# Eighteen more stages of unread products on TensorE ahead of two gram products

## The edit

Ten more times between 88.98 and 96.65 in FILLS_B, which lie between kv and gram of batch 0, and eight more between 125.06 and 128.94, which lie right before gram of batch 1. Each is one more `fill` stage, of three products. The other lists stay as they are.

```diff
         FILLS_B = (-909090910, -818181820, -727272730, -636363640, -545454550, -454545459, -363636369, -272727279, -181818189, -90909099.1, -8, 40.6,
-                   41.1, 88.125, 106.625, 112.625, 119.5, 124.5, 130.875, 144.625, 149.8125, 153.125, 156.4375, 160.16667, 160.58333, 161.25, 187.25,
-                   217)
+                   41.1, 88.125, 88.9772727, 89.8295455, 90.6818182, 91.5340909, 92.3863636, 93.2386364, 94.0909091, 94.9431818, 95.7954545,
+                   96.6477273, 106.625, 112.625, 119.5, 124.5, 125.055556, 125.611111, 126.166667, 126.722222, 127.277778, 127.833333, 128.388889,
+                   128.944444, 130.875, 144.625, 149.8125, 153.125, 156.4375, 160.16667, 160.58333, 161.25, 187.25, 217)
```

## The computation

```python
qkv = einsum('bnc,oc->bno', layernorm(h), W_qkv) + b_qkv   # 16 heads of 4 channels
k, v = _layernorm(k, kln_w, kln_b), _layernorm(v, vln_w, vln_b)
kv  = einsum('bhnd,bhne->bhde', k, v) / HW                 # the gram product
out = einsum('bhnd,bhde->bhne', q, kv)
h  += gelu((out + x) @ W_proj.T + b_proj) + x              # x = layernorm(h)
h  += experts(layernorm(h))                                # the best 2 of 8, all 8 computed
```

## Baseline

| | |
|---|---|
| time, median of 3 runs | 791.94 us (790.62 to 796.68) |
| profiled execution | 796.31 us, span 794.2 us |
| granted TensorE clock, mean | 0.95 of full speed |
| busy: TensorE, VectorE, ScalarE, GpSimd | 710.0, 615.5, 452.0, 436.3 us |
| TensorE busy from 450 to 500 us, granted clock | 47.90 of 50 us, 1.00 |
| VectorE busy from 450 to 500 us | 45.35 of 50 us |
| fill products before | 132, median 379 ns |

### Its profile

The page is one execution under the profiler, slowest core; times in us unless marked ns, Lnnn a source line. Parts: engine busy times, 40 slices in busy tenths (PEclk is TensorE's granted clock), DMA queues, the critical chain, the costliest instruction groups (busy, mean ns, idle before and its releaser), DMA issues. The chain is left out here.

```text
span 794.2 us, 15813 instructions
## 1 busy us (share of the span) xinstructions
PE 710.0 (89%) x4619; PEld 481.1 (61%) x4619; DVE 615.5 (77%) x2308; ACT 452.0 (57%) x956; POOL 436.3 (55%) x470
## 2 busy tenths in 40 slices
PE   3699999998997799995689999999999999999994
PEld 1477776676764457663346666666666666666672
DVE  4568989999889546577789998999999899775421
ACT  2266656565552056660356776666777666677552
POOL 4654327776566700236757877777787774323321
PEclk9599999999999799996599999999999999999998
DMA  7930000000000013321032122333321222333020
GB/s 215 331 120 14 11 12 19 20 22 11 4 5 4 5 40 88 96 76 25 7 63 61 35 44 57 66 66 67 66 54 24 64 60 65 66 66 65 14 60 14
DMA packets 60976, 43.69 MB, mean 55 GB/s; under 512 B 29100, under 2 KB 56252, under 8 KB 60636
## 3 DMA queue, kind: packets, MB, share of 16 engines
q1 hardware_dynamic: 51820, 36.35, 18.3%
q0 software_dynamic: 7200, 4.17, 2.6%
q10 hardware_dynamic: 1872, 2.18, 0.9%
HBM read 31.66 MB, written 13.47 MB: 57 GB/s over the span
## 5 line engine op out<-in xcount | busy, mean ns | idle before, releaser
L787 ACT ACTIVATE scratch<-psum,fb 128x512 f32<-128x512 f32 (+2 forms) x288 | 171.9, 666 | 55.4 <-PE psum L1213 41.5
L700 PE MATMUL psum<-scratch,w_fw 128*64 128x256 f32 (+2 forms) x1152 | 136.5, 376 | 1.6 <-DVE prob L1050 0.8
L569 POOL DMA_INDIRECT uu<-expert_out,slot_i x80 | 85.7, 1071 | 89.8 <-DMA expert_out<-X 69.4
L610 POOL TENSOR_TENSOR prob<-prob,scratch 128x256 f32<-128x256 f32 (+2 forms) x126 | 80.8, 642 | 94.2 <-DVE scratch L1050 91.0
L1151 POOL DMA_INDIRECT slots_buf<-xt,slot_i x80 | 81.5, 1018 | 50.5 <-issue 32.5
L700 PEld LDWEIGHTS psum<-scratch,w_fw 128*64 128x64 f32 x1152 | 78.6, 136 | 41.6 <-issue 11.4
L1137 POOL DMA_INDIRECT emb<-in_table,w_ids x64 | 63.3, 989 | 58.7 <-DVE stats L1579 36.0
L1212 PE MATMUL psum<-kh,fw_hi 128*128 128x512 f32 x176 | 77.4, 440 | 3.7 <-ACT scratch L787 3.7
L1477 ACT ACTIVATE prob<-psum 128x292 f32<-128x292 f32 (+1 forms) x160 | 55.2, 397 | 40.8 <-PE psum L1279 40.5
L1050 DVE SCALAR_TENSOR_TENSOR scratch<-psum,w_fb,X 128x256 f32<-128x256 f32 (+1 forms) x119 | 53.8, 459 | 25.6 <-PE psum L700 25.1
L1213 PE MATMUL psum<-kh,fw_lo 128*128 128x512 f32 x176 | 69.5, 395 | 0.0
(11 more groups left out here) (272 smaller groups left out, 1642.3 us busy)
## 6 DMA issues: line engine op xcount, KB each, us to landing
X<-share_buf SPq DMA_DIRECT2D x32, 512.0 KB
slots_buf<-zeros SPq DMA_DIRECT2D x8, 352.0 KB, 5.4
expert_out<-zeros SPq DMA_DIRECT2D x8, 352.0 KB, 4.3
out<-H SPq DMA_DIRECT2D x16, 128.0 KB
X<-in_patches ACTq DMA_DIRECT2D x3, 576.0 KB, 8.0
slots_buf<-xt,slot_i POOLq DMA_INDIRECT x80, 2.2
uu<-expert_out,slot_i POOLq DMA_INDIRECT x80, 2.5
emb<-in_table,w_ids POOLq DMA_INDIRECT x64, 2.5
```

The costliest lines, as they stand in the source:

```text
L569: pool.indirect_dma_start(yg[b % 2][0:rows, s, :], None, expert_out, bass.IndirectOffsetOnAxis(slot_i[0:rows, b, (s + 1) % SLOTS:(s + 1) % ...
L610: pool.tensor_tensor(total[t % 2][:, 0:z], total[t % 2][:, 0:z], part[m % PARTS][:, 0:z], ALU.add).then_inc(sem("summed"), 1)
L700: last = pe.matmul(bank(6 + n % 2)[h * D:(h + 1) * D, 0:z], w["fw2"][:, e * J + j, :], hid[(J * n + j) % (J * UNITS)][:, h * z:(h + 1) * z ...
L787: act.activation(hid[m % (J * UNITS)][:, 0:z], bank(2 + m % 4)[:, 0:z], ACT.Gelu, bias=fb1[:, e * J + j:e * J + j + 1]).then_inc(sem("gelu ...
```

## Measured

Change in run time: -0.37%.

The changed kernel took 792.88 us (median of 22 runs), the kernel before 795.54 us in the 22 runs beside it: a ratio of 0.9963, 95% interval 0.9948 to 0.9978. The medians lie 2.7 us apart (0.9967 by themselves).

A forecast was written before the change was run, and what follows sets the result against it. VectorE was taken to limit how much of TensorE's shorter products counts; 2.2 us up to the second gram product and as much after it make 4.5 us, so 792 - 4.5 = 787.5 us, range 783.5 to 791.8 us.

The forecast's parts named there:

- both gram products shrink: At the second layer's start, each of two gram products on the path was to fall from 1.52 to 0.91 us.
- the stages fit their gaps: Before the two gram products, ten stages (6.5 us) and eight (5.2 us) were to fit idle 6.88 and 5.61 us, barely.
- The forecast's way to the other side: Clock falls anyway, stages cost 1.28 us, both gram products are held up, about 802 us; slower by over 1%: chance 0.05.
- TensorE stays at 2.4 GHz: With both gaps filled, TensorE keeps full clock; key-value products of 2.62 us shrink by roughly 1.2 us, twice.
- the forecast's 4.5 us: Expected whole gain: about 2.2 us up to the second gram product and as much again after it.
- From 410 us on ... at full clock, so an earlier start there moves the end by the same amount: After 410 us TensorE is busy nearly throughout at full clock, so the 4.5 us gained carries through to the end.
- the level: The time of the kernel before, taken as 792 us, from which the gain of 4.5 us was subtracted.

## Review

### Why the forecast had the direction right and missed its range

**The main cause.** The change makes the kernel 0.37% faster (0.9963, 0.9948 to 0.9978) because unread products keep TensorE's clock at its upper level while it would wait for VectorE, and the real products behind them run faster. With products of 16 columns in place of 512 in the same eighteen places the kernel took 796.45 us against 796.57 (0.9998), and the mean clock from 355 to 425 us was 0.76 as before; with the full ones it was 0.85 and 0.88 in two traces. Over whole executions the median of the mean clock was 0.948 before, 0.948 with 16 columns and 0.961 with the change.

**Right: both gram products shrink. Nearly right: the stages fit their gaps.** The forecast put ten stages, 6.5 us, into 6.88 us of idle time and eight, 5.2 us, into 5.61. The first gram product started as soon as VectorE was done, and both fell from 1.52 us to 0.92 and 0.89. The second row began at half clock in the first trace of the change, and the gram product behind it started 0.6 us after VectorE was done (384.23 against 383.62 us); in the second trace it was 0.2 us. That small loss was not in the sum. The forecast's way to the other side, with the clock low under the new stages and both gram products held up to 802 us in all, did not come: the first row of 33 products took 7.30 us, all at full clock.

**Wrong: "TensorE stays at 2.4 GHz".** This is the first step that failed. The forecast took the key-value product of 2.62 us to shrink by 1.2 us, twice, more than half of its 4.5 us. It stayed at 2.62 us both times, in two traces of the change. Behind each gram product comes a row of small products of 0.3 us. Behind the first, each waits 0.4 to 0.7 us until VectorE has read the last result; no gap is long, but TensorE was busy for only 3.24 of the 5 us from 365 to 370, and the clock fell at 368 us. Behind the second it fell at 388 us, with one wait of 1.55 us just before:

```profile
365.00:370.00 5.00, 3.24 (x23) 2.22 (x23) 3.67 (x21) 0.30 (x1) 4.02 (x4) 0.81 0.11 23
385.00:390.00 5.00, 3.04 (x17) 1.98 (x15) 4.23 (x12) 0.84 (x3) 3.73 (x4) 0.86 0.04 7
```

With 22 single unread products in those short waits too, the clock stayed at 1.00 until 396 us and both key-value products took 1.44 us. The Trainium skill, page "TensorE: Matmul & The Clock Gate", section "Loop structure matters more than you think", counts VectorE's copy out of PSUM as harmless to the clock where the next products follow immediately; here they had to wait for the copy, and this trace shows the fall.

**The size of the local gain was partly luck.** From the key-value product of batch 0 to the gram product of batch 2 the forecast's 4.5 us came out as 2.36 us in one trace of the change (51.45 to 49.09) and as 4.40 in another (47.05). Up to the second gram product it expected 2.2 us, and the traces show 1.47 and 2.87. The 4.40 is close to the 4.5, though the key-value products gave none of it. Some of it was in no term of the sum: 0.67 us in both traces is a pair of VectorE operations ahead of the second gram product that took 0.89 us in place of 1.56.

**Wrong: "From 410 us on ... at full clock, so an earlier start there moves the end by the same amount".** In the change's second trace 4.40 us were gained at the gram product of batch 2 and 2.98 at that of batch 3; with the group of eight stages alone 2.50 became a loss of 0.15, and with every wait filled up to 396 us 6.50 became 3.22. Each time the clock was low somewhere between 406 and 418 us, where the kernel before had 1.00. The same products in the same order, with no idle time between them, took 4.38 us there in the kernel before and 7.25 us with every wait filled, so the low clock is what took most of the time back. In the change's first trace it was low from 426 us, and of the 2.36 us gained 0.81 were left at the gram product of batch 4. Why it falls there was not settled. Between 406 and 430 us it fell in all five traces that came to the gram product of batch 2 by 2.3 us or more sooner than the kernel before, and in none of the other three (the kernel before, and two that came 0.40 and 1.26 us sooner). One trace of each kernel is too few to call that a rule. In that first trace more was lost later, at a clock of 1.00: from the key-value product of batch 0 to the end of the span it took 438.1 us against 436.7 before, and the second trace 434.4.

**Wrong: the level.** The forecast subtracted 4.5 us from 792 us, the median of three runs of a kernel whose single runs scatter over several microseconds (these three from 790.62 to 796.68). Over 22 runs it is 795.54 us. Of the 5.4 us by which the forecast of 787.5 us missed 792.88, 3.5 come from this level and 1.8 from the gain, which was 2.7 us and not 4.5. Either error alone would have left the time inside the range of 783.5 to 791.8 us (795.54 - 4.5 = 791.0 and 792 - 2.7 = 789.3); both together put it outside.

**The two parts.** The ten stages alone gave 0.9975 (0.9941 to 1.0008) and the eight alone 0.9971 (0.9942 to 1.0001). Each part is too small to be told from nothing by its own interval; only the pair is.

### What to carry to other kernels

Filling TensorE's idle time with unread products paid here where real work on the critical chain came right behind, and where they ended about when the other engine did; it was the work in them that counted, not their being there. Look beyond the one long gap: a row of short products, each waiting for a copy, came before a fall of the clock as well. And follow a local gain to the end of the trace: here part of it, and once all, was lost again behind the place of the change. And for a change worth half a per cent, take the baseline from many runs and compare stretches between marks in several traces.

### What the runs showed of the hardware

- The clock fell without any long gap. In the change's first trace the longest wait from 358 to 368 us was 0.72 us, and the clock was at half from 368 to 378 us.
- The same kernel has its falls in other places from one execution to the next: at 426 us in one trace of the change, around 409 us in the other. The first fall differed in length as well (half clock from 368 to 378 us in one, to 374 in the other), and the stretch from the key-value product of batch 0 to the gram product of batch 2 by 2 us (49.09 and 47.05).
- 33 products of 128x512 in bf16 in a row, each with its weight load, came 0.216 us apart at full clock; products of 16 columns came 0.03 us apart (30 of them in 0.90 us).
- VectorE's normalization ahead of the second gram product (two operations) took 1.56 us in the kernel before and 0.89 us in both traces of the change. It was 0.89 us with the ten stages alone too, 1.56 with the eight alone and 1.26 with products of 16 columns, so it goes with what comes ahead of it and not with the products right beside it. GpSimd's work on the same batches stood elsewhere in time; nothing was run to say that it is the reason. It is 0.67 us of the 2.36 that the first trace had gained at the gram product of batch 2. Before and after:

```profile
385.13 1.56 DVE L880 TENSOR_TENSOR scratch<-xt,prob 128x320 f32<-128x320 f32 x2
382.73 0.89 DVE L881 TENSOR_TENSOR scratch<-xt,prob 128x320 f32<-128x320 f32 x2
```
